# A DLRM tower on one core: ten tables by lookup in place of eleven, indices loaded into all partitions, and one tile's layers written ahead of the last dot products

## The chip, the core and the metric

The kernel runs on one core of one Trainium2 chip. The metric is the device time of one execution in microseconds (us). The core's engines work side by side and meet through semaphores: TensorE (PE in the profile, with its weight loads as PEld), VectorE (DVE), ScalarE (ACT), GpSimd (POOL), and SyncE (SP), which here only issues DMA transfers.

## The reference, cut to what matters

A batch of 512 samples has 128 dense features and 26 indices into 26 embedding tables whose rows have 128 float32 values. The tables have 1000, 1250, 12500 or 125000 rows.

```
e = stack([tbl_f[ids[:, f]] for f in range(26)], axis=1)        # 512 x 26 x 128
sd = einsum('bfd,bd->bf', e, dense)                             # 26 dot products with the dense row
ss = einsum('bfd,bgd->bfg', e, e); pairs = ss[:, iu, ju]        # 325 dot products of pairs
h = concat([dense, sd, pairs, dense], axis=1)                   # 512 x 607
h = maximum(h @ W_top1 + b_top1, 0)                             # 607 -> 512
h = maximum(h @ W_top2 + b_top2, 0)                             # 512 -> 256
y = h @ W_top3                                                  # 256 -> 1
```

## The kernel before, in words

The 26 rows of each sample and the dense row have to stand side by side in SBUF, transposed, as `embT[128 dims, 512 samples, 32 slots]`. Two ways lead there.

**By lookup.** The eleven tables of 1000 rows (`ONEHOT_TABLES`) are loaded whole (L226), 125 partitions by 8 chunks by 128 values. ScalarE writes each table rounded to fp32r as `high` (L330), VectorE writes the rest as `low` (L402) and, for each of 8 chunks, a `onehot` matrix of 125 rows by 512 samples by comparing the sample's index with the row's number (L394). TensorE multiplies: 16 matmuls of 512 columns per table (L485), eight with `high` and eight with `low`. ScalarE copies the result into its slot of `embT` (L347). For the comparison each partition needs the index less its own first row. The indices arrive as 32 rows (L373), are turned to fp16 (L377), and one small matmul per table (`spread_ids`, L458) spreads them over the partitions and subtracts the row's base; ScalarE copies its result to `ids_h` (L320). The matrix for that, `spread_f`, is loaded by SP and its lower part is zeroed by GpSimd (L261) before GpSimd's first gather. The last two tables (T9, T10) are computed for the first 256 samples ahead of the first dot products and for the other 256 behind them (L498).

**By gather.** The other 15 tables are read by index: GpSimd issues one indirect DMA per table and tile of 128 samples, 60 in all (L274), into `rows`. Through the tables' part a gather waits for `table_selected`, three gathers per table (`GATHERS_PER_TABLE`); from gather 40 on (`LATER_GATHERS`) nothing but the reuse of `rows` holds them, that is the transposes of the tile two before. TensorE transposes the gathered rows in batches of four (L520), ScalarE or VectorE places a batch into `embT` (L314, L387 through `place_batch`; which of the two by `PLACERS`).

**The four tiles.** For each tile of 128 samples TensorE computes the dot products with 64 matmuls (L540, `dots`), the two halves of `dots` are copied into `pairs` by ScalarE and VectorE (L314, L387, 16 copies each), and `pairs` and the dense features go through layer 1 (L567, L556), relu, layer 2 (L584), relu, layer 3 (L591).

The order of all engines is written out in one list, `STEPS` (L190): T table, T9.1 a late quarter of a table, A its placing, B2.1 batch 1 of tile 2 (transposes and placing), D dots, C copies in two halves, P the dense part of layer 1, L layer 1, R relu, M layer 2, H relu, Y layer 3, V result. Each engine walks the list and does its share of each step. So what stands in the list between two steps is what TensorE has to do while ScalarE or VectorE finish the first. The DMA issues of SP (L238 to L254) and of GpSimd have orders of their own.

Of the kernel before, what the change touches and what calls it, by code (L numbers as in the profile page):

```python
# [6 lines left out]
BATCH = 512  # L7
# [7 lines left out]
ONEHOT_TABLES = [0, 3, 4, 5, 7, 11, 15, 17, 18, 19, 21]  # L15
# [7 lines left out]
ID_ROWS = 32  # L23

# [4 lines left out]
ID_BUFFERS = 3  # L29
SLOTS = FEATURES + 1  # L30
# [23 lines left out]
def dlrm_tower(nc, gather_ids, onehot_ids, spread, tables, dense_t, w_pairs, w_dense, small, w2, identity,  # L54
# [13 lines left out]
    PAUSED_TABLES = range(2, 10)  # L68
    WARMING = 29
    WARMING_BETWEEN = 6  # L70
# [4 lines left out]
    with ctx:  # L75
# [14 lines left out]
        ids_i = sb("ids_i", [ID_ROWS, BATCH], I32)  # L90
        ids_f = sb("ids_f", [128, BATCH], F16)
        spread_f = sb("spread_f", [128, N_ONEHOT * ROW_PARTS], F16)
# [24 lines left out]
        relative = banks[2:4]  # L117
# [13 lines left out]
        spread_loaded = sem("spread_loaded")  # L131
        onehot_ids_loaded = sem("onehot_ids_loaded")
# [7 lines left out]
        ids_padded = sem("ids_padded")  # L140
        spread_padded = sem("spread_padded")
        ids_converted = sem("ids_converted")
        ids_spread = sem("ids_spread")
# [23 lines left out]
        def half(i):  # L167
            return CHUNKS[i] // 2
# [15 lines left out]
        def loads_of(i):  # L184
# [6 lines left out]
            T0 T1 B0.0 T2 T3 B0.1 T4 B0.2 T5 B0.3 T6 B1.0 T7 B1.1 T8 B1.2 T9.0 B1.3 T10.0 T9.1  # L191
            D0 C0.0 T9.2 T9.3 T9.4 A9 T10.1 T10.2 T10.3 T10.4 C0.1 P0 B2.0 A10
# [22 lines left out]
        MLP_LOADS = [(smalls[:, :], small), (wd[:, :, :], w_dense), (w2s[:, :, :], w2)]  # L215
# [6 lines left out]
        def _(sp):  # L222
# [16 lines left out]
            sp.dma_start(spread_f[0:ID_ROWS, :], spread).then_inc(spread_loaded, 16)  # L239
            for n, (first, last) in enumerate(parts(0)):  # L240
                load_rows(0, first, last, first_loaded[n])
            load_table(1)
            load_table(2)
            sp.dma_start(ident[:, :], identity).then_inc(ident_loaded, 16)
# [67 lines left out]
        def _(act):  # L312
# [60 lines left out]
            act.dma_start(ids_i[:, :], onehot_ids).then_inc(onehot_ids_loaded, 16)  # L373
            act.wait_ge(zeros_ready, 1)
            nc.scalar.activation(warmed[:, :], zeros[:, :], ACT.Identity)
            act.wait_ge(onehot_ids_loaded, 16)
            nc.scalar.copy(ids_f[0:ID_ROWS, :], ids_i[:, :]).then_inc(ids_converted, 1)  # L377
# [7 lines left out]
        def _(dve):  # L385
# [20 lines left out]
            def step(kind, t, i=0):  # L406
                if kind == "table" and i == 0:
# [9 lines left out]
                    if t + 1 == N_ONEHOT:  # L417
                        dve.wait_ge(mlp_loaded, MLP_LOADED)
# [17 lines left out]

            for first, last in ((ID_ROWS, 64), (64, 128)):
                nc.vector.memset(ids_f[first:last, :], 0.0).then_inc(ids_padded, 1)
            for n in range(2):
                make_onehot(0, half(0) * n, half(0) * (n + 1))  # L440
                split_low(0, n)
# [4 lines left out]
        def _(pe):  # L446
# [3 lines left out]
            def spread_ids(i):  # L450
                if i == 0:
                    pe.wait_ge(ids_padded, 2)
                    pe.wait_ge(spread_padded, 2)
                    pe.wait_ge(spread_loaded, 16)
                    pe.wait_ge(ids_converted, 1)
                if i >= len(relative):
                    pe.wait_ge(ids_relative, i - len(relative) + 1)
                nc.tensor.matmul(relative[i % 2][0:ROW_PARTS, :], spread_f[:, ROW_PARTS * i:ROW_PARTS * (i + 1)],  # L458
                                 ids_f[:, :], start=True, stop=True
                                 ).then_inc(ids_spread, 1)  # L460

# [4 lines left out]
            def step(kind, t, i=0):  # L466
                if kind == "table" and i == 0:
                    if 0 < t < N_ONEHOT - IDS_AHEAD:
                        spread_ids(t + IDS_AHEAD)
# [20 lines left out]
                    if t == 0:  # L490
                        spread_ids(IDS_AHEAD)
# [31 lines left out]
                elif kind == "dots":  # L523
# [3 lines left out]
                    if t == 0:  # L527
                        pe.wait_ge(dense_placed, 1)
                        pe.wait_ge(ids_relative, N_ONEHOT)
# [138 lines left out]
```

## Time and profile before

| what | us |
|---|---|
| median of 3 runs | 144.77 (143.99 to 144.93) |
| the profiled execution | 144.75 |
| its span, first to last instruction | 143.0 |
| PE busy | 107.7 (75%) |
| VectorE busy | 72.2 (50%) |
| ScalarE busy | 64.0 (45%) |
| GpSimd busy | 63.2 (44%) |
| idle time of VectorE ahead of L387, most of it waiting for the dots | 55.7 |
| PE idle ahead of L540 | 28.5 |

The page gives busy time by engine, the span in 40 slices of 3.6 us each, the chain of work that ended last, and the costliest groups of instructions. The profiled execution is 1.75 us longer than its span; the difference lies before the first and after the last instruction. Three stretches show in the slices: the tables (up to 54 us, all engines busy), a stretch from 56 to 90 us where only GpSimd is steadily busy and the TensorE clock granted falls to half, and the work of the four tiles from 90 us on.

### The profile page before, as it was taken

The numbers are of one execution on the slowest core, as the hardware profiler recorded it, in microseconds if no ns is written. First come the engines' busy times: TensorE is split into PE (matmuls) and PEld (weight loads), VectorE is DVE, ScalarE is ACT, GpSimd is POOL, SyncE is SP. The second block draws the span as 40 slices with busy tenths as digits, with TensorE's granted clock in tenths as the row PEclk, the third lists the DMA queues.
The fourth block names the chain that finished last, engine by engine and source line by source line (L and its number), as shares of the span: only waits on it lengthen the run. The fifth ranks groups of instructions, "written<-read, shape, count | busy, mean of one in ns | idle before, by whom it ended". The sixth has DMA issues, their size and how long they took to land.

```text
span 143.0 us, 2729 instructions
## 1 busy us (share of the span) xinstructions
PE 107.7 (75%) x1078; PEld 94.2 (66%) x1078; DVE 72.2 (50%) x192; ACT 64.0 (45%) x131; POOL 63.2 (44%) x66
## 2 busy tenths in 40 slices
PE   7999999999969864231211102899999999999894
PEld 7667888888848854111111001799999999999892
DVE  1399999999999950000000000084297099308401
ACT  6464778992999571000000000087368056508321
POOL 7878775775777577777777770000000000000000
PEclk9999999999999999955555555579999999999999
DMA  4899966799995112121111220000000000000000
GB/s 100 248 219 216 260 183 185 199 283 280 260 249 166 41 37 55 55 62 54 47 46 55 55 55 18 0 0 7 0 5 0 5 0 0 5 5 0 0 0 1
DMA packets 5030, 12.35 MB, mean 86 GB/s; under 512 B 1725, under 2 KB 1853, under 8 KB 5018
## 3 DMA queue, kind: packets, MB, share of 16 engines
q1 hardware_dynamic: 3050, 8.18, 20.6%
q0 software_dynamic: 1920, 3.94, 10.6%
q8 instruction: 8, 0.13, 0.4%
q10 hardware_dynamic: 48, 0.07, 0.1%
q14 instruction: 4, 0.03, 0.1%
HBM read 12.18 MB, written 0.00 MB: 85 GB/s over the span
## 4 chain that ended last, share of the span: by engine, by line
PE 62%; issue 21%; ACT 10%; DVE 4%; another core or an unknown queue 2%; ACTq 0%
PE dots L540 16%; PE dots L485 13%; PE hidden L567 8%; PE hidden L485 5%; ACT embT L347 4%; DVE pairs L387 3%; PE last_layers L464 3%; ACT embT L314 3%; PE turned L520 2%; PE dots L458 2%; PE hidden L584 2%; PE hidden L556 2%; PE last_layers L584 2%; PE last_layers L498 2%
## 5 line engine op out<-in xcount | busy, mean ns | idle before, releaser
L274 POOL DMA_INDIRECT rows<-tbl,gather_idx x60 | 60.5, 1009 | 21.8 <-issue 16.6
L387 DVE COPY pairs<-dots 31x128 f32<-31x128 f32 (+5 forms) x64 | 18.4, 287 | 55.7 <-PE dots L540 53.8
L540 PE MATMUL dots<-embT 128*64 128x54 f32 x512 | 22.8, 235 | 28.5 <-issue 27.8
L540 PEld LDWEIGHTS dots<-embT 128*64 128x64 f32 x512 | 20.2, 148 | 31.2 <-issue 31.0
L314 ACT COPY pairs<-dots 31x128 f32<-31x128 f32 (+5 forms) x64 | 16.1, 251 | 50.1 <-PE dots L540 48.7
L394 DVE TENSOR_SCALAR onehot<-ids_h 125x512 fp32r<-125x512 f16 x88 | 32.2, 427 | 4.1 <-issue 4.1
L485 PE MATMUL dots<-onehot,high 125*128 125x512 f32 (+1 forms) x64 | 23.0, 382 | 0.0
L485 PE MATMUL dots<-onehot,low 125*128 125x512 f32 (+1 forms) x64 | 21.9, 367 | 0.4 <-issue 0.4
L330 ACT CAST high<-table 125x1024 fp32r<-125x1024 f32 (+1 forms) x12 | 11.8, 982 | 8.1 <-DMA table<-tbl 5.1
L402 DVE TENSOR_TENSOR low<-table,high 125x512 fp32r<-125x512 f32 x22 | 15.1, 685 | 0.3
L567 PE MATMUL hidden<-pairs,wp 128*128 128x128 f32 x112 | 13.5, 277 | 0.4 <-DVE pairs L387 0.4
L485 PEld LDWEIGHTS dots<-onehot,low 125*128 125x128 f32 x64 | 11.9, 188 | 2.5 <-issue 0.4
L485 PEld LDWEIGHTS dots<-onehot,high 125*128 125x128 f32 x64 | 12.0, 188 | 2.4 <-DVE onehot L394 0.5
L567 PEld LDWEIGHTS hidden<-pairs,wp 128*128 128x128 f32 x112 | 12.9, 192 | 0.8 <-ACT pairs L314 0.5
L485 PE MATMUL hidden<-onehot,high 125*128 125x512 f32 x24 | 9.8, 410 | 0.0
L485 PE MATMUL hidden<-onehot,low 125*128 125x512 f32 x24 | 9.4, 390 | 0.0
L347 ACT COPY embT<-dots 128x512 f32<-128x512 f32 (+1 forms) x8 | 8.0, 1002 | 0.8 <-remote 0.8
L320 ACT CAST ids_h<-dots 125x512 f16<-125x512 f32 x11 | 6.8, 620 | 2.2 <-issue 1.9
L314 ACT COPY embT<-turned 128x512 f32<-128x512 f32 x6 | 6.6, 1095 | 1.6 <-PE turned L520 1.1
L520 PE MATMUL turned<-ident,rows 128*128 128x128 f32 x39 | 6.0, 274 | 0.0
L464 PE MATMUL last_layers<-zeros 128*128 128x128 f16 x47 | 5.1, 289 | 1.0 <-DVE zeros L435 1.0
L366 ACT ACTIVATE h<-hidden 128x256 f32<-128x256 f32 x7 | 2.5, 382 | 7.4 <-PE hidden L567 7.4
(54 smaller groups left out, 110.3 us busy)
## 6 DMA issues: line engine op xcount, KB each, us to landing
table<-tbl SPq DMA_DIRECT2D x10, 448.0 KB
wp<-w_pairs SPq DMA_DIRECT2D x2, 512.0 KB
rows<-tbl,gather_idx POOLq DMA_INDIRECT x60
table<-tbl SPq DMA_DIRECT2D x10, 52.0 KB
wd<-w_dense SPq DMA_DIRECT2D x1, 512.0 KB
w2s<-w SPq DMA_DIRECT2D x1, 512.0 KB
table<-tbl SPq DMA_DIRECT2D x2, 224.0 KB
denseT<-dense_t SPq DMA_DIRECT2D x1, 256.0 KB
```

What stands on the lines that cost most here:

```text
L274: pool.indirect_dma_start(out=rows[:, t % 2, n, :], out_offset=None, in_=tables[GATHERED_TABLES[n]][:, :], in_offset=bass.IndirectOffsetOn ...
L314: return nc.scalar.copy(dst, src)
L330: nc.scalar.copy(high[i % STAGES][:, first:last, :], table[i % TABLE_BUFFERS][:, first:last, :]).then_inc(high_ready, 1)
L347: nc.scalar.copy(embT[:, samples, TABLE_SLOT[t]], selected[t % STAGES][:, samples]).then_inc(table_placed, 1)
L387: return nc.vector.tensor_copy(dst, src)
L394: nc.vector.tensor_scalar(onehot[i % STAGES][:, c, :], ids_h[:, i % ID_BUFFERS, :], float(c), None, ALU.is_equal).then_inc(onehot_ready, 1)
L402: nc.vector.tensor_tensor(low[i % STAGES][:, first:last, :], table[i % TABLE_BUFFERS][:, first:last, :], high[i % STAGES][:, first:last, : ...
L464: nc.tensor.matmul(last_layers[:, 0:128], zeros[:, :], zeros[:, :], start=True, stop=True)
L485: last = nc.tensor.matmul(selected[t % STAGES][:, samples], part[t % STAGES][:, c, :], onehot[t % STAGES][:, c, samples], start=(part is h ...
L520: last = nc.tensor.transpose(transposes_of(n)[:, m, :], rows[:, t % 2, BATCH_T * i + m, :], ident[:, :])
L540: last = nc.tensor.matmul(dots[64 * h:64 * (h + 1), g, 0:2 * SLOTS], embT[:, s:s + 2, :].rearrange("p u s -> p (u s)"), embT[:, s:s + 2, 0 ...
L567: last = nc.tensor.matmul(hidden_block(t, m), wp[:, c, cols(m)], pairs[:, t % 2, c, :], start=False, stop=(c == PAIR_CHUNKS - 1), skip_gro ...
```

## The change

- One table (21) goes from lookup to gather: ten tables by lookup, 16 gathered, 64 gathers in four full batches of four per tile. `LATER_GATHERS` is 37 where it was 40.
- No spreads: the indices of each table are read by DMA into all 128 partitions (256 KB each, ten loads, three buffers), and ScalarE subtracts the row base in the same instruction that makes `ids_h` (a bias from `first_row`). The matrix `spread_f`, its load, its zeroing on GpSimd, and the eleven matmuls L458 are gone. The warming matmuls are 44 in one run where they were 29 and three times 6.
- SP's order: each table's load has the next table's indices ahead of it; the weights, which stood between the loads of the last tables, follow the last table. `wd` has a semaphore of its own.
- The list `STEPS`: batches B2.2 and B2.3 one place later, and in the third tile L2.1, Y1, M2 and H2 ahead of the last batch B3.3 and the last dots D3; Y2 ahead of L3.

TensorE's order around the last dots, before: from batch 1 of tile 3 (`turned`, then `hidden<-denseT` of P2) to the first block of layer 1 of tile 3.

```order
L520 MATMUL turned<-ident,rows 128x128 x4
L556 MATMUL hidden<-denseT,wd 128x128 x4
L584 MATMUL last_layers<-h,w2s 128x128 x4
L584 MATMUL hidden<-h,w2s 128x128 x4
L520 MATMUL turned<-ident,rows 128x128 x4
L520 MATMUL dots<-ident,rows 128x128 x3
L567 MATMUL hidden<-pairs,wp 128x128 x8
L540 MATMUL dots<-embT 64x54 x64
L591 MATMUL last_layers<-h,smalls 1x128 x2
L567 MATMUL hidden<-pairs,wp 128x128 x8
L556 MATMUL hidden<-denseT,wd 128x128 x2
```

The same place in the changed kernel.

```order
L502 MATMUL turned<-ident,rows 128x128 x4
L536 MATMUL hidden<-denseT,wd 128x128 x4
L566 MATMUL last_layers<-h,w2s 128x128 x4
L566 MATMUL hidden<-h,w2s 128x128 x4
L502 MATMUL turned<-ident,rows 128x128 x4
L549 MATMUL hidden<-pairs,wp 128x128 x16
L573 MATMUL last_layers<-h,smalls 1x128 x2
L566 MATMUL last_layers<-h,w2s 128x128 x4
L566 MATMUL hidden<-h,w2s 128x128 x4
L502 MATMUL dots<-ident,rows 128x128 x4
L521 MATMUL dots<-embT 64x54 x64
```

The last batch (`dots<-ident,rows`) stood ahead of half a layer 1 and the dots; now it stands directly ahead of the dots, and layers 1, 2 and 3 of earlier tiles stand ahead of it.

SP's order at the start, before:

```order
L238 DMA gather_idx<-gather_ids 128x60
L239 DMA spread_f<-spread 32x1375
L226 DMA table<-tbl 112x512
L226 DMA table<-tbl 13x512
L226 DMA table<-tbl 112x512
L226 DMA table<-tbl 13x512
L226 DMA table<-tbl 112x1024
L226 DMA table<-tbl 13x1024
```

and in the changed kernel:

```order
L237 DMA gather_idx<-gather_ids 128x64
L219 DMA table<-tbl 112x512
L219 DMA table<-tbl 13x512
L219 DMA table<-tbl 112x512
L219 DMA table<-tbl 13x512
L230 DMA ids_b<-onehot_ids 128x512
L219 DMA table<-tbl 112x1024
L219 DMA table<-tbl 13x1024
```

The first table moves one issue up; an index load of 128 partitions by 512 stands ahead of each later table.

```diff
-ONEHOT_TABLES = [0, 3, 4, 5, 7, 11, 15, 17, 18, 19, 21]
+ONEHOT_TABLES = [0, 3, 4, 5, 7, 11, 15, 17, 18, 19]
...
-    PAUSED_TABLES = range(2, 10)
-    WARMING = 29
-    WARMING_BETWEEN = 6
+    PAUSED_TABLES = range(2, 9)
+    WARMING = 44
...
-            D1 C1.0 B2.1 B2.2 L0.0 L0.1 R0.0 R0.1 C1.1 P1 B2.3 M0 H0
-            D2 Y0 C2.0 V0 B3.0 L1.0 L1.1 R1.0 R1.1 C2.1 B3.1 P2 M1 H1 B3.2 B3.3 L2.0 R2.0
-            D3 Y1 C3.0 V1 L2.1 R2.1 C3.1 P3 M2 H2
-            L3.0 R3.0 Y2 V2 L3.1 R3.1 M3 H3 Y3 V3""".split()]
+            D1 C1.0 B2.1 L0.0 L0.1 R0.0 R0.1 C1.1 P1 B2.2 M0 H0 B2.3
+            D2 Y0 C2.0 V0 B3.0 L1.0 L1.1 R1.0 R1.1 C2.1 B3.1 P2 M1 H1 B3.2 L2.0 R2.0 L2.1 R2.1 Y1 V1 M2 H2 B3.3
+            D3 C3.0 C3.1 P3 Y2 V2
+            L3.0 R3.0 L3.1 R3.1 M3 H3 Y3 V3""".split()]
...
+            def load_ids(i):
+                if i >= RAW_BUFFERS:
+                    sp.wait_ge(ids_relative, i - RAW_BUFFERS + 1)
+                sp.dma_start(ids_b[:, i % RAW_BUFFERS, :], onehot_ids[i, :].partition_broadcast(128)
+                             ).then_inc(ids_loaded[i % RAW_BUFFERS], 16)
...
-            load_table(3)
-            load_table(4)
-            sp.dma_start(denseT[:, :], dense_t).then_inc(dense_loaded, 16)
-            load_table(5)
-            for i in range(6, N_ONEHOT):
+            for i in range(TABLE_BUFFERS, N_ONEHOT):
+                if i + 1 < N_ONEHOT:
+                    load_ids(i + 1)
                 load_table(i)
-                if i - 6 < len(MLP_LOADS):
-                    load_weights(i - 6)
+                if i == 4:
+                    sp.dma_start(denseT[:, :], dense_t).then_inc(dense_loaded, 16)
+            sp.dma_start(wd[:, :, :], w_dense).then_inc(wd_loaded, 16)
+            for n in range(len(MLP_LOADS)):
+                load_weights(n)
...
-            for start, end in ((ID_ROWS, 64), (64, 128)):
-                nc.gpsimd.memset(spread_f[start:end, :], 0.0).then_inc(spread_padded, 1)
...
-                act.wait_ge(ids_spread, i + 1)
+                act.wait_ge(ids_loaded[i % RAW_BUFFERS], 16 * (i // RAW_BUFFERS + 1))
...
-                nc.scalar.copy(ids_h[:, i % ID_BUFFERS, :], relative[i % 2][0:ROW_PARTS, :]).then_inc(ids_relative, 1)
+                nc.scalar.activation(ids_h[:, i % ID_BUFFERS, :], ids_b[0:ROW_PARTS, i % RAW_BUFFERS, :], ACT.Identity,
+                                     bias=first_row[:, 0:1]).then_inc(ids_relative, 1)
...
-                        dve.wait_ge(mlp_loaded, MLP_LOADED)
+                        dve.wait_ge(wd_loaded, 16)
```

## Rows read from the trace of the kernel before

**Rows 1.** The page's second part: busy tenths in 40 slices of 3.6 us.

```profile
DVE  1399999999999950000000000084297099308401
POOL 7878775775777577777777770000000000000000
PEclk9999999999999999955555555579999999999999
```

**Rows 2.** Busy time by stretch: us, PE, PEld, DVE, ACT, POOL busy (count), granted clock, DMA share, GB/s.

```profile
7.00:53.60 46.60, 43.44 (x220) 35.53 (x218) 44.74 (x109) 35.89 (x44) 33.16 (x33) 1.00 0.73 199
54.30:55.80 1.50, 1.38 (x40) 1.28 (x40) 0.00 (x0) 0.00 (x0) 1.06 (x2) 1.00 0.16 44
55.80:85.60 29.80, 5.60 (x36) 4.07 (x36) 0.00 (x0) 0.00 (x0) 22.62 (x24) 0.58 0.19 54
85.60:90.30 4.70, 1.19 (x4) 0.72 (x4) 0.00 (x0) 0.00 (x0) 0.04 (x1) 0.50 0.05 14
```

**Rows 3.** The chain that ended last, in order of time: start, us, what.

```profile
53.65 0.59 ACT embT L347
...
54.38 1.38 PE dots L540 x40
...
90.31 2.82 PE dots L540 x48
...
98.75 3.87 PE dots L540 x128
...
124.49 3.90 PE dots L540 x128
...
128.41 0.28 DVE pairs L387
```

**Rows 4.** The timeline of GpSimd: start, us, instruction [idle before it].

```profile
3.44 1.09 POOL L274 DMA_INDIRECT rows<-tbl,gather_idx  x1 [0.16 <-issue]
...
83.45 0.95 POOL L274 DMA_INDIRECT rows<-tbl,gather_idx  x1 [0.31 <-issue]
84.70 0.94 POOL L274 DMA_INDIRECT rows<-tbl,gather_idx  x1 [0.30 <-issue]
```

**Rows 5.** The timeline of the DMA issues of SP, tables 8 and 10.

```profile
29.28 0.76 SPq L226 DMA_DIRECT2D table<-tbl  x2
...
37.41 0.76 SPq L226 DMA_DIRECT2D table<-tbl  x2
```

**Rows 6.** DMA queues in the window 7.0 to 53.6 us: packets, MB, share of 16 engines.

```profile
q1 hardware_dynamic: 2413, 7.07, 54.4%
```

**Rows 7.** The timeline of PE around the last dots.

```profile
122.54 1.95 PE L567 MATMUL hidden<-pairs,wp 128*128 128x128 f32 x16
124.42 3.94 PE L540 MATMUL dots<-embT 128*64 128x54 f32 x128
128.29 0.60 PE L591 MATMUL last_layers<-h,smalls 128*1 128x128 f32 x4
128.82 2.05 PE L567 MATMUL hidden<-pairs,wp 128*128 128x128 f32 x16
130.71 0.61 PE L556 MATMUL hidden<-denseT,wd 128*128 128x128 f32 x4
131.15 0.61 PE L556 MATMUL turned<-denseT,wd 128*128 128x128 f32 x4
131.60 1.06 PE L584 MATMUL last_layers<-h,w2s 128*128 128x128 f32 x8
132.49 1.06 PE L584 MATMUL hidden<-h,w2s 128*128 128x128 f32 x8
133.93 2.02 PE L567 MATMUL hidden<-pairs,wp 128*128 128x128 f32 x16 [0.38 <-DVE pairs L387]
135.89 0.60 PE L591 MATMUL last_layers<-h,smalls 128*1 128x128 f32 x4
```

**Rows 8.** The timeline of VectorE: a placing of a batch, and the result's copy.

```profile
120.54 1.06 DVE L387 COPY embT<-turned 128x512 f32<-128x512 f32 x1
...
130.99 0.28 DVE L432 COPY wd<-last_layers 1x128 f32<-1x128 f32 x1
```

More of the change, by code:

```diff
@@ L29 @@
 ID_BUFFERS = 3
+RAW_BUFFERS = 3
 SLOTS = FEATURES + 1
@@ L51, with dlrm_tower @@
 PAIR_COPIES += [(0, 1, 8, 5, 3, 14), (3, 0, 19, 1, 4, 23), (3, 0, 5, 1, 4, 7), (1, 0, 14, 1, 4, 19)]
-def dlrm_tower(nc, gather_ids, onehot_ids, spread, tables, dense_t, w_pairs, w_dense, small, w2, identity,
+def dlrm_tower(nc, gather_ids, onehot_ids, row_base, tables, dense_t, w_pairs, w_dense, small, w2, identity,
                out):
@@ L89, in dlrm_tower @@
         ident = sb("ident", [128, 128])
-        ids_i = sb("ids_i", [ID_ROWS, BATCH], I32)
-        ids_f = sb("ids_f", [128, BATCH], F16)
-        spread_f = sb("spread_f", [128, N_ONEHOT * ROW_PARTS], F16)
+        ids_b = sb("ids_b", [128, RAW_BUFFERS, BATCH], I32)
+        first_row = sb("first_row", [ROW_PARTS, 1])
         ids_h = sb("ids_h", [ROW_PARTS, ID_BUFFERS, BATCH], F16)
@@ L130, in dlrm_tower @@
         ident_loaded = sem("ident_loaded")
-        spread_loaded = sem("spread_loaded")
-        onehot_ids_loaded = sem("onehot_ids_loaded")
+        rows_loaded = sem("rows_loaded")
+        ids_loaded = [sem(f"ids_loaded{i}") for i in range(RAW_BUFFERS)]
+        wd_loaded = sem("wd_loaded")
         first_loaded = [sem(f"first_loaded{i}") for i in range(2)]
@@ L213, in placed_by @@
             return sum(batch_placer(b) == engine for b in range(n))
-        MLP_LOADS = [(smalls[:, :], small), (wd[:, :, :], w_dense), (w2s[:, :, :], w2)]
+        MLP_LOADS = [(smalls[:, :], small), (w2s[:, :, :], w2)]
         MLP_LOADS += [(wp[:, c:last, :], w_pairs[:, c:last, :]) for c, last in ((0, 2), (2, PAIR_CHUNKS))]
@@ L435, in _ @@
             nc.vector.memset(zeros[:, :], 0.0).then_inc(zeros_ready, 1)
[L437 to L441, printed above, removed]
+            make_onehot(0, 0, half(0) + 2)
+            split_low(0, 0)
+            make_onehot(0, half(0) + 2, CHUNKS[0])
+            split_low(0, 1)
             for s in STEPS:
@@ L597, in _ @@
             warm(WARMING)
-            for i in range(IDS_AHEAD):
-                spread_ids(i)
-                warm(WARMING_BETWEEN)
             for s in STEPS:
@@ L634 @@
     padded = np.concatenate([w1, np.zeros((1, HIDDEN1), w1.dtype), bias])
-    spread = np.zeros((ID_ROWS, N_ONEHOT * ROW_PARTS), np.float16)
-    for i in range(N_ONEHOT):
-        spread[i, ROW_PARTS * i:ROW_PARTS * (i + 1)] = 1.0
-        spread[N_ONEHOT, ROW_PARTS * i:ROW_PARTS * (i + 1)] = np.arange(0, -ONEHOT_ROWS[i], -CHUNKS[i])
+    row_base = np.arange(0, -ROW_PARTS * CHUNKS[0], -CHUNKS[0], dtype=np.float32).reshape(ROW_PARTS, 1)
+    assert len(set(CHUNKS)) == 1
     order = np.arange(BATCH).reshape(-1, 2, TILE // 4).transpose(0, 2, 1).reshape(-1)
     ids = ids[order]
-    onehot_ids = np.zeros((ID_ROWS, BATCH), np.int32)
-    onehot_ids[0:N_ONEHOT] = ids[:, ONEHOT_TABLES].T
-    onehot_ids[N_ONEHOT] = 1
     arrays = {
         "gather_ids": ids[:, GATHERED_TABLES].reshape(TILES, TILE, N_GATHERED).transpose(1, 0, 2),
-        "onehot_ids": onehot_ids,
-        "spread": spread,
+        "onehot_ids": ids[:, ONEHOT_TABLES].T,
+        "row_base": row_base,
         "dense_t": np.asarray(inputs["r_dense_features"]).T,
@@ L663 @@
     out = nc.dram_tensor("out", (1, BATCH), mybir.dt.float32, kind="ExternalOutput").ap()
-    dlrm_tower(nc, aps["gather_ids"], aps["onehot_ids"], aps["spread"], [aps[f"tbl_{f}"] for f in range(FEATURES)], aps["dense_t"], aps["w_pairs"], aps["w_dense"],
+    dlrm_tower(nc, aps["gather_ids"], aps["onehot_ids"], aps["row_base"], [aps[f"tbl_{f}"] for f in range(FEATURES)], aps["dense_t"], aps["w_pairs"], aps["w_dense"],
                aps["small"], aps["w2"], aps["identity"], out)
```

39 lines of the change are left out of this document (10 added, 29 removed).

## The prediction

> **What bounds the kernel now.** I read the slices first: VectorE is at nine tenths through the tables, then at zero for ten slices, while GpSimd stays at seven tenths and the granted clock falls to half [rows 1]. The busy time by stretch says what that hole is [rows 2]: from 55.8 to 85.6 us TensorE executes 36 records of the first tile's dots, ScalarE and VectorE nothing, GpSimd 24 gathers. The chain of waits gives the same from its side [rows 3]: the first dots start at 54.38, right behind the last placing of a table; 40 of their 128 records go by in 1.38 us, the last 48 take 2.82 us from 90.31 on, and the 40 between them spread over 34 us. The same 128 records take 3.87 us in the second tile and 3.90 us in the last. So the first dots cost 93.1 - 54.4 = 38.7 us where they need 3.9: a stall of **34.8 us**, a quarter of the time. There is no semaphore in that row of 64 matmuls, so the stall is not a wait that the program wrote, and the profile names no releaser. Before it the tables are bounded by VectorE: 44.74 us busy of 46.6 [rows 2], one table each 4.06 us (29.28 to 37.41 is two tables) [rows 5]. Behind it TensorE is in the chain without a hole from 90.3 to 128.4, and then the copies of the last dots, layers and results follow to 143.0.
>
> A second chain runs beside all this: 60 gathers from 3.44 to 85.64, in the end one each 1.25 us [rows 4]. It would set the end if the stall were not there, since the last batch needs the last gather.
>
> **The change part by part.** The sum is made against the profiled execution, 144.75 us, of which 143.0 is the span and 1.75 lies around it; the median, 144.77, is the same.
>
> *One table less.* The tables' part loses 4.06 us [rows 5]. TensorE's eleven small matmuls were beside VectorE's bound and bring nothing by themselves.
>
> *The indices by DMA.* Ten loads of 256 KB, 2.6 MB, come to the tables' part; 0.5 MB of table 21 leaves it, and the weights (2 MB) move behind it. The queue of SP moved 7.07 MB with 54.4% of 46.6 us, that is 25.4 us or 279 GB/s of full use [rows 6]. A table then needs 512 KB and 256 KB of indices, 2.8 us of each 4.06, with the gathers beside it some 3.6: hidden, without much room. At the start it is not hidden: the third table stands behind three index loads (786 KB) in place of 64 and 86 KB, 0.64 MB or 2.3 us at that rate, less 0.45 for the issue of `spread_f` that is gone. Bounds: 0 and 5 us (if each later table lost 0.3 too); I take +1.5. So the first dots start at 54.4 - 4.06 + 1.5 = **51.8**.
>
> *GpSimd.* Its zeroing goes, so that its first gather starts some 0.3 us earlier; four gathers more at 1.25 us are +5.0 [rows 4]. Last gather: **+4.7**, record end at 90.3, landed about 1.3 us later (DMA is at 0.05 in the stretch from 85.6 on [rows 2]), so 91.6.
>
> *The last dots moved back.* Ahead of them stand now the other half of layer 1 (128.82 to 130.71, 1.9 us), layer 3 of tile 1 (0.53) and layer 2 (131.60 to 133.38, 1.8) [rows 7]. They were free before, under the copies of the last dots, and are on the path now: +4.2. The last batch's placing by VectorE, 1.06 us and two semaphore steps, 1.25 in all [rows 8], was under layer 1; now it stands bare ahead of the dots: +1.25. The same for batch B2.3 ahead of the third tile's dots, where layer 2 covered it: +1.25. Two of the four added transposes lie here, 0.22. Behind the last dots the result's copy, 0.3 with its gap, leaves VectorE's row of copies [rows 8], and layer 3 (135.89 to 136.41, 0.53) leaves the place between the blocks of layer 1 [rows 7]: -0.84. Sum of the tail where TensorE has no wait: 4.2 + 1.25 + 1.25 + 0.22 - 0.84 = **+6.1**. The order pays only where TensorE would wait for the last gather anyway.
>
> So everything hangs on the stall. If it stays, the kernel pays for four more gathers or for the tail; if it goes, 34.8 us go, and the gather chain becomes the bound.
>
> **The forecast: the stall goes.** For it: 33 gathers run beside the tables with DMA at 0.73, and TensorE is 43.4 of 46.6 us busy [rows 2]; 40 records of the dots go at full pace with a gather in flight; three other rows of dots have none of it. So neither the gathers nor the small matmuls alone make it; it takes a coincidence, which another start, other buffers and another instruction stream may not repeat. The Trainium skill, SBUF — State Buffer, section "SBUF: two separate sides", says that engine ports and DMA ports are separate and that TensorE never waits there for anyone. By that rule gathers can't hold TensorE and their number does not matter to it. The trace agrees for the tables' stretch; for 55.8 to 90.3 it shows a TensorE that is held by something.
>
> Then: dots 51.8 to 55.7; the second tile's dots 5.6 us behind that (93.1 to 98.7 before [rows 3]), 61.3; from there to the last dots 25.7 us before (98.7 to 124.4) and 6.9 more now (all of the tail's items but the -0.84), 93.9. Batch B3.2 needs gather 59, landed at 91.6 - 5.0 = 86.6, and its place in this row is 85.8: +0.8. The last gather at 91.6 is in time for its place, 92.9. Last dots at 94.7, the end 18.6 - 0.84 = 17.8 later: 112.5, and 1.75 around: **114 us**. Its own range is 110 (nothing lost at the start, the gathers a little quicker) to 122 (DMA short by 5 us, and the clock: below).
>
> **Rivals.**
>
> *The stall stays and ends with the gathers: 155.5 us, slower.* Its place is the first dots, its price the full gather chain. For it: the four records between 85.6 and 90.3, behind GpSimd's last gather at 85.64, come at twice the pace of the stretch before, and full pace is back at 90.31, so the end of the stall is near the end of the gathers. Against it: nothing of it is seen beside the first 33 gathers. Then full pace returns at 90.3 + 4.7, the dots end at 97.8, and the tail costs 6.1 more: 144.75 + 4.7 + 6.1. It decides as soon as GpSimd's 20 or more unheld gathers behind the tables are enough to hold TensorE, whatever the build.
>
> *The stall stays with its length, 148.3 us, slower.* It starts with the dots, 2.6 us earlier: 144.75 - 2.6 + 6.1. Nothing in the rows sets a length; it gets less.
>
> *The stall shrinks or moves, about 125 to 146.* If VectorE is still busy with `wd` and the memset when the dots start, more of them may pass before the slow pace begins (40 of 128 passed now). Small chance.
>
> *The clock falls under the last copies: +2 on any of these.* Before, TensorE had 5 us of work under the copies of the last dots; now it has the dense part and one layer 3, 1.4 us, and some 4 us of nothing. The granted clock is 0.58 over the 29.8 us from 55.8 on [rows 2], so it fell from 2.4 to 1.2 GHz some 5 us into the stretch, after TensorE had run a few records at a time with gaps between. 48 records at half clock took 2.82 us against 1.45 of the second tile's [rows 3], so layers 1 and 2 of the last tile, 5.7 us, would lose about 2 before the clock is back. The Trainium skill, TensorE: Matmul & The Clock Gate, Part 1, says that the slow clock is the default and activity releases it. By that the gap is a risk, which the sum leaves out and the range takes in.
>
> **How the numbers follow.** Stall gone 0.50, stays to the end of the gathers 0.30, stays with its length 0.12, shrinks 0.08. Forecast 114. A range that leaves out no more than 2 in 10 must hold the first two: from 110 to 157 (155.5 and some of the clock's 2). Faster by over 1% is the first case and most of the last, 0.56; within 1%, which is about what a measurement tells here, 0.04; slower the second and third with a bit of the last, 0.40.
>
> **What would show it.** Right: the first tile's 128 records in about 4 us from 50 to 54 on, no stretch of VectorE at zero longer than a few us, the clock high through, the last batch's transposes released by the last gather near 92. The tail: last dots to the end 17.8 us. Wrong: the first dots still slow. Then their end against GpSimd's last gather tells the first rival (about 7.5 us behind it, as now: 93.1 and 85.6) from the second (38.7 us behind their start). If tables take over 4.4 us each, with ScalarE waiting for `ids_b` or `table`, the estimate of the index loads was wrong.

## The result

The changed kernel takes 161.42 us (median of ten runs, 160.19 to 165.81) where the kernel before takes 144.77 (ten runs): a ratio of 1.112, 95% interval 1.108 to 1.116. Four of the ten, those of 162.88 us and more, fell in a slower state of the chip, and the ratio goes by the other six. The forecast was 114, its range 110 to 157. The stall did not go. It stayed, began inside the first dots and ended 5 us behind the gathers. The profiled execution took 159.56 us.

The page of the changed kernel, its slices of 3.9 us each; they answer to [rows 1]:

```profile
span 157.8 us, 2657 instructions
...
DVE  0389979999899000000000000833851970217401
...
POOL 0677758775778577777777720000000000000000
PEclk9969999999998778555555555699999999999869
```

VectorE's hole is twelve slices long now, GpSimd works through the first ten of them, and the clock falls again near the end (8, 6). Busy time by stretch, with the columns of [rows 2]:

```profile
7.00:50.00 43.00, 37.31 (x169) 29.15 (x170) 40.49 (x100) 29.92 (x36) 31.68 (x31) 0.96 1.00 255
56.00:90.00 34.00, 9.81 (x96) 7.62 (x96) 0.00 (x0) 0.01 (x1) 25.73 (x28) 0.56 0.19 53
```

In 34 us TensorE executes 96 records, 59 of them in the first 4 us; 28 gathers are issued, the DMA engines are at 0.19. The first row is new too: DMA is at 1.00 through the tables, where it was at 0.73.

The timeline of TensorE and of GpSimd in the changed kernel (start, us, engine, line, operation, records; in brackets the idle time ahead and what ended it):

```profile
56.73 3.20 PE L521 MATMUL dots<-embT 128*64 128x54 f32 x55
60.43 0.30 PE L521 MATMUL dots<-embT 128*64 128x54 f32 x3 [0.49 <-issue]
...
96.30 0.25 PE L521 MATMUL dots<-embT 128*64 128x54 f32 x1 [0.45 <-issue]
96.99 1.97 PE L521 MATMUL dots<-embT 128*64 128x54 f32 x32 [0.45 <-issue]
...
104.77 3.94 PE L521 MATMUL dots<-embT 128*64 128x54 f32 x128
...
117.58 3.94 PE L521 MATMUL dots<-embT 128*64 128x54 f32 x128 [1.15 <-issue]
...
132.03 2.05 PE L549 MATMUL hidden<-pairs,wp 128*128 128x128 f32 x16 [0.47 <-ACT h L366]
...
134.98 1.16 PE L566 MATMUL last_layers<-h,w2s 128*128 128x128 f32 x8 [0.37 <-DVE wd L432]
...
138.62 3.94 PE L521 MATMUL dots<-embT 128*64 128x54 f32 x128 [1.15 <-issue]
...
147.81 2.71 PE L549 MATMUL hidden<-pairs,wp 128*128 128x128 f32 x16 [3.63 <-DVE pairs L387]
150.31 2.93 PE L549 MATMUL turned<-pairs,wp 128*128 128x128 f32 x16
```

```profile
4.76 1.08 POOL L273 DMA_INDIRECT rows<-tbl,gather_idx  x1 [4.32 <-DMA gather_idx<-gather_ids]
...
91.00 0.94 POOL L273 DMA_INDIRECT rows<-tbl,gather_idx  x1 [0.30 <-issue]
```

The last record of a gather ends at 91.94 and full pace is back at 96.99, 5.05 us behind it; before it was 85.64 and 90.31 [rows 3, 4]. The difference of the two profiled executions is 14.8 us (spans 157.8 and 143.0), and it adds up by place: second dots 6.1 us later (104.8 and 98.7), third 1.3 more (12.8 us behind them, 11.5 before), last 6.8 more (21.0 and 14.2), the end 0.6 more (19.2 and 18.6). The first 6.1 is the gather chain: it starts 1.3 us later and has four more gathers of 1.25.

### The profile page after: what moved, and what is told of

It reads as the page before. It is cut to its first block, busy times and chain, and to the rows that moved or that the text cites. A ratio compares the mean times of both kernels' runs of the same rounds, so it can differ in the third digit from the quotient of the medians.

```text
span 157.8 us, 2657 instructions
## 1 busy us (share of the span) xinstructions
PE 109.7 (70%) x1052; PEld 95.6 (61%) x1052; DVE 68.5 (43%) x180; ACT 62.0 (39%) x127; POOL 65.1 (41%) x68
## 4 chain that ended last, share of the span: by engine, by line
PE 47%; issue 29%; POOL 12%; DVE 6%; DMA 3%; another core or an unknown queue 1%; ACT 1%
PE dots L521 15%; POOL rows L273 12%; PE hidden L549 9%; PE dots L469 8%; DMA rows<-tbl,gather_idx 3%; DVE pairs L387 3%; PE last_layers L566 2%; PE turned L502 2%; PE hidden L566 2%; PE last_layers L480 2%; PE turned L549 2%; PE hidden L536 2%; DVE onehot L394 2%; PE hidden L480 1%
## 5 line engine op out<-in xcount | busy, mean ns | idle before, releaser
L273 POOL DMA_INDIRECT rows<-tbl,gather_idx x64 | 64.9, 1014 | 26.6 <-issue 18.0
L521 PE MATMUL dots<-embT 128*64 128x54 f32 x512 | 24.2, 241 | 32.2 <-issue 32.2
L521 PEld LDWEIGHTS dots<-embT 128*64 128x64 f32 x512 | 21.3, 155 | 35.3 <-issue 35.2
L394 DVE TENSOR_SCALAR onehot<-ids_h 125x512 fp32r<-125x512 f16 x80 | 29.6, 429 | 5.4 <-issue 5.4
L549 PE MATMUL hidden<-pairs,wp 128*128 128x128 f32 x112 | 14.2, 285 | 4.1 <-DVE pairs L387 3.6
L330 ACT CAST high<-table 125x1024 fp32r<-125x1024 f32 (+1 forms) x11 | 10.6, 972 | 12.0 <-DMA table<-tbl 9.5
L402 DVE TENSOR_TENSOR low<-table,high 125x512 fp32r<-125x512 f32 x20 | 13.7, 687 | 2.5 <-issue 2.3
L469 PE MATMUL hidden<-onehot,high 125*128 125x512 f32 (+1 forms) x24 | 8.5, 366 | 0.0
L319 ACT ACTIVATE ids_h<-ids_b,first_row 125x512 f16<-125x512 int32 x10 | 7.1, 714 | 3.3 <-DMA first_row<-row_base 2.2
L469 PE MATMUL hidden<-onehot,low 125*128 125x512 f32 (+1 forms) x24 | 8.2, 354 | 0.0
L502 PEld LDWEIGHTS turned<-ident,rows 128*128 128x128 f32 x40 | 4.8, 146 | 3.2 <-issue 2.2
```

The costliest lines, as they stand in the source:

```text
L273: pool.indirect_dma_start(out=rows[:, t % 2, n, :], out_offset=None, in_=tables[GATHERED_TABLES[n]][:, :], in_offset=bass.IndirectOffsetOn ...
L319: nc.scalar.activation(ids_h[:, i % ID_BUFFERS, :], ids_b[0:ROW_PARTS, i % RAW_BUFFERS, :], ACT.Identity, bias=first_row[:, 0:1]).then_inc ...
L330: nc.scalar.copy(high[i % STAGES][:, first:last, :], table[i % TABLE_BUFFERS][:, first:last, :]).then_inc(high_ready, 1)
L394: nc.vector.tensor_scalar(onehot[i % STAGES][:, c, :], ids_h[:, i % ID_BUFFERS, :], float(c), None, ALU.is_equal).then_inc(onehot_ready, 1)
L402: nc.vector.tensor_tensor(low[i % STAGES][:, first:last, :], table[i % TABLE_BUFFERS][:, first:last, :], high[i % STAGES][:, first:last, : ...
L469: last = nc.tensor.matmul(selected[t % STAGES][:, samples], part[t % STAGES][:, c, :], onehot[t % STAGES][:, c, samples], start=(part is h ...
```

## The experiments

All kernels are the one before with one edit, unless it says otherwise. Each ratio is against the kernel before, run beside it.

### Which of the gathers, the instruction and the other engines it is

**Gathers kept from the first dots** (`hold`).

```diff
-    HELD_BY_DOTS = {}
+    HELD_BY_DOTS = {35: 1}
```

> The kernel before, with gather 35 and all behind it held until the first tile's dots are done. Theory G (GpSimd's running gathers hold TensorE's small matmuls): nothing is gathered in the first dots, so their 128 records take 3.9 to 5 us from about 54 on; the 25 gathers left then run from 58 to about 90, and either the second tile's dots are slow in their turn (total near 145) or, if only many small matmuls with nothing else suffer, the total is 112 to 120. Theory F (the position in TensorE's instruction stream makes the stall): the first dots stay slow for about 34 us and the total is over 165, since the gathers start only behind them. Theory I (the idle ScalarE and VectorE make it): as F, the first dots stay slow.

140.57 us, ratio 0.973 (0.966 to 0.980). The timeline of TensorE, then of GpSimd:

```profile
54.17 3.94 PE L540 MATMUL dots<-embT 128*64 128x54 f32 x128 [1.51 <-issue]
...
63.36 0.82 PE L540 MATMUL dots<-embT 128*64 128x54 f32 x21 [0.38 <-DVE pairs L387]
64.52 0.34 PE L540 MATMUL dots<-embT 128*64 128x54 f32 x4 [0.35 <-issue]
...
94.09 4.09 PE L540 MATMUL dots<-embT 128*64 128x54 f32 x71 [0.35 <-issue]
```

```profile
58.89 0.94 POOL L274 DMA_INDIRECT rows<-tbl,gather_idx  x1 [5.00 <-PE dots L540]
```

With no gather beside them the first dots take 3.94 us in place of 38.7, with the same instructions and data. The stall moves to the second dots, some 5 us behind the gather at 58.89, and ends 4 us behind the last. So gathers hold TensorE. The clock does not: in the kernel before it is granted in full (1.00) from 55.8 to 60.0 us, and TensorE executes 14 records in those 4.2 us.

**The late table halves ahead of the first dots** (`late_first`).

```diff
-            D0 C0.0 T9.2 T9.3 T9.4 A9 T10.1 T10.2 T10.3 T10.4 C0.1 P0 B2.0 A10
+            T9.2 T9.3 T9.4 A9 T10.1 T10.2 T10.3 T10.4 A10 D0 C0.0 C0.1 P0 B2.0
```

> The kernel before, with the second halves of tables 9 and 10 (28 matmuls of 256 columns) computed ahead of the first dots, not behind them. Theory G: the 28 matmuls take 3.4 us as large matmuls do beside gathers, and then the dots stall to about 5 us behind GpSimd's last gather: total within 2 us of 144.8, a little less. Theory F: the stall comes at the same count of instructions, that is partly in the 28 matmuls. Theory I: ScalarE places tables while the 28 matmuls run, so the stall begins behind that, with the dots; total the same.

146.8 us, ratio 1.016 (1.009 to 1.024). The 28 matmuls of 256 columns pass, the dots start at 56.09 and are slow from 56.7 until 90.07, where the last 85 records run on.

**32 more matmuls at the start** (`shift64`): `WARMING = 29` becomes 61.

> The kernel before, with 32 more warming matmuls at the start, that is 64 more instructions ahead of everything on TensorE. Theory G: the first matmul of table 0 is later by up to 3 us, the dots start later by as much, and full pace comes at the same time as before, 90 us, with GpSimd's last gather; total 144 to 147. Theory F: the slow records are other ones of the 128 (64 instructions earlier, so that nearly all dots are behind or in front of the slow place), and the length of the stall changes by 10 us or more.

150.1 us, ratio 1.039 (1.033 to 1.045), above the 144 to 147 expected: with the tables the gathers come 5 us later too. The dots start at 59.72 and have 34 fast records; full pace is back at 95.58, behind a last gather that ends at 90.74. The stall keeps to the gathers, not to a place in the instruction stream.

**ScalarE kept busy** (`act_busy`): 24 activations between the tables and its first copy of dots.

> The kernel before, with 24 small activations of about 0.3 us each on ScalarE (into a buffer of its own) while TensorE computes the first dots. Theory I: the dots run at full pace as long as ScalarE is busy, about 7 us, so they end by 59 and the total falls by 20 us or more. Theories G and F: no change of the stall, total 144 to 146.

145.43 us, ratio 1.005 (1.000 to 1.010); slow from 55.3 on, while ScalarE was busy until 58. An idle ScalarE is not the condition.

**Gathers kept from all dots but the last** (`hold_each`): `HELD_BY_DOTS = {35: 1, 39: 2, 45: 3}`.

> The kernel before, with the gathers held at three places: 35 to 38 run behind the first tile's dots, 39 to 44 behind the second's, 45 to 59 behind the third's, so that no gather runs while TensorE computes any tile's dots. Theory G1 (running gathers stall the dots alone, not the 128-column matmuls of the layers): each tile's dots take 3.9 to 4.5 us, the third's end near 80, the 15 gathers behind it end near 100, and the total is 118 to 124. Theory G2 (gathers stall any long run of small matmuls, the layers too): the dots are quick but layer 1 of tiles 0 and 1 takes tens of us beside gathers, total 135 or more.

140.36 us, ratio 0.966 (0.958 to 0.974). All four rows of dots run without the stall, and still most of the gain is missing. Some of it is waits for the gathers (5.27 and 6.09 us). The rest is this, in the timelines of TensorE and ScalarE:

```profile
98.16 5.38 PE L567 MATMUL hidden<-pairs,wp 128*128 128x128 f32 x32
103.38 0.60 PE L520 MATMUL turned<-ident,rows 128*128 128x128 f32 x4
103.81 1.06 PE L556 MATMUL hidden<-denseT,wd 128*128 128x128 f32 x8
112.74 0.55 PE L584 MATMUL last_layers<-h,w2s 128*128 128x128 f32 x1 [7.87 <-ACT h L366]
```

```profile
112.21 0.66 ACT L366 ACTIVATE h<-hidden 128x256 f32<-128x256 f32 x2 [19.33 <-remote]
```

Layer 1 is through by 103.5, but ScalarE, which waits for just that, starts at 112.21, behind the last gathers (issued until 109.3). So it isn't only that TensorE's instructions are held: by the trace, what waits for a finished one goes on 8.7 us late too.

### The tail and the tables apart

Each of these three was executed twice.

**The new order of the tail in the kernel before** (`before_newtail`): the rows D1 to L3 of `STEPS` from the changed kernel.

> The kernel before, with the changed order of steps from the second tile's dots on (B2.2 and B2.3 later; L2.1, Y1, M2, H2 ahead of B3.3 and D3; Y2 ahead of L3), nothing else changed. If the tail costs what the trace of the changed kernel shows: +1.2 ahead of the third dots, +6.7 ahead of the last, +0.6 behind them (the clock's fall included), so 152 to 154. By the sum of the prediction +5.9: 150.7.

154.75 us, ratio 1.065 (1.053 to 1.076), which is +9.4 us.

**The old order in the changed kernel** (`after_oldtail`).

> The changed kernel with the old order of steps from the second tile's dots on. The mirror of the run above: 161.4 less 8.3 is 153 if the tail's cost is its own and adds to the rest; the first dots end where they end in the changed kernel, about 99 us.

152.27 us, ratio 1.047 (1.036 to 1.059): 9.1 us below the changed kernel by the medians. In the traces, from the start of the second dots to the end, the new order takes 8.8 us more than the old one in the kernel before (53.1 and 44.3) and 8.6 in the changed one (53.0 and 44.5).

**Ten tables and 64 gathers alone** (`ten_spread`): indices by the small matmuls, old tail.

> The kernel before with ten tables and 64 gathers, spreads and weights' places as before, old tail. Theory G (the stall ends with the gathers): GpSimd's last gather ends at 85.6 + 5.0 = 90.6, the first dots at 98, total 144.8 + 5.0 + 0.2 = 150. If the index loads of the changed kernel cost nothing of their own this would equal the run with the old tail; theory D (the loads at the start hold the gather indices back by 1.3 us) puts it 1.3 us or more below it.

152.07 us, ratio 1.046 (1.035 to 1.057). The same as the kernel above within the measurement, so loading the indices over all partitions costs nothing that shows in the end: what is late at the dots' start vanishes in the stall. The loss is thus some 7 us for one table turned into gathers, and 9 for the tail. TensorE's timeline ahead of the first dots, which start at 55.12:

```profile
51.74 1.11 PE L521 MATMUL last_layers<-ident,rows 128*128 128x128 f32 x4 [2.91 <-DMA rows<-tbl,gather_idx]
```

These are the transposes of batch B1.3. VectorE's work for the tables had ended at 46.3; it was gather 32, issued from 49.22 to 50.17, that TensorE waited for.

### An idle VectorE: a condition that fell

In every stall so far VectorE had been idle. I took that for the condition.

**Work for VectorE beside the first dots** (`dve_two_inputs`: 12 subtractions of 128x512; `dve_one_input`: 18 comparisons with one fp16 input).

```diff
+                if t == 0 and engine == 1:
+                    for n in range(12):
+                        eng.wait_ge(filler_done, max(1, n))
+                        nc.vector.tensor_tensor(spare[:, n % 2, :], filler_in[:, :], filler_in[:, :], ALU.subtract).then_inc(filler_done, 1)
```

> The kernel before, with 12 subtractions of 128x512 float32 on VectorE (two SBUF inputs, into a spare buffer), one after the other, while TensorE computes the first dots; about 8 us of work. Theory V (gathers hold TensorE only while VectorE is idle, as it is in every stall seen and in no stretch without one): the first dots take 3.9 us and end near 58.5, the total falls by about 30 us, or the stall moves to the second tile's dots and ends with the gathers, total near 141. Theory G alone (VectorE does not matter): the stall starts within 3 us of the dots' start and ends 5 us behind the last gather, total 145 to 147.

> The same with 18 comparisons of 128x512 float16 on VectorE (the form of the one-hot instructions, one input), about 7 us of work. If theory V holds and any work on VectorE is enough: as the run with two inputs. If V holds only for instructions that read two inputs: the stall stays as it is, total 145 to 147. Theory G alone: the same, 145 to 147.

142.35 us, ratio 0.983 (0.972 to 0.994), and 142.77 us (two executions, 140.57 and 144.98, no interval). TensorE and GpSimd of the first:

```profile
55.12 5.49 PE L548 MATMUL dots<-embT 128*64 128x54 f32 x128 [1.40 <-ACT embT L354]
```

```profile
53.30 6.32 POOL L277 DMA_INDIRECT rows<-tbl,gather_idx  x1 [0.30 <-issue]
59.92 0.95 POOL L277 DMA_INDIRECT rows<-tbl,gather_idx  x1 [0.30 <-issue]
```

The first row looks like proof. GpSimd's rows say otherwise: one gather took 6.32 us in place of 0.94, as long as VectorE's work lasted (6.04 us in the run with one input). The filling had stopped the gathers, so these runs repeat `hold` and say nothing of VectorE. The Trainium skill, GPSIMD Engine Reference, section "Specifications", has GpSimd's SBUF interfaces shared with VectorE, with contention where VectorE runs a two-port mode or reads two inputs from SBUF. The trace agrees for these two runs, with the 6.32 and 6.04 us.

**The same work in each wait of VectorE for dots** (`filled_before`: 14, 8, 6 and 6 subtractions).

> The kernel before with subtractions of 128x512 on VectorE (0.6 us each, into a spare buffer) in each of its waits for the dots: 14, 8, 6 and 6 of them for the four tiles. Theory V (gathers hold TensorE only while VectorE is idle): no dots are slow, the first end at 60, the second's at 70, the third's near 81, the last wait for the last gather near 92, total 112 to 120, below both kernels. If the stall also comes in the shorter idle times of VectorE inside the layers: some us lost in each, 120 to 130. Theory G alone: 141 or more.

142.13 us, ratio 0.984 (0.980 to 0.988). VectorE, TensorE and GpSimd:

```profile
65.22 4.99 DVE L304 TENSOR_TENSOR spare<-filler_in 128x512 f32<-128x512 f32 x8
...
99.34 2.55 DVE L396 COPY pairs<-dots 31x128 f32<-31x128 f32 x8 [29.13 <-PE dots L550]
```

```profile
65.33 2.42 PE L550 MATMUL dots<-embT 128*64 128x54 f32 x47 [2.21 <-DVE pairs L396]
68.28 0.46 PE L550 MATMUL dots<-embT 128*64 128x54 f32 x3 [0.52 <-issue]
68.99 0.25 PE L550 MATMUL dots<-embT 128*64 128x54 f32 x1 [0.25 <-issue]
```

```profile
53.39 7.52 POOL L278 DMA_INDIRECT rows<-tbl,gather_idx  x1 [0.30 <-issue]
...
67.64 0.94 POOL L278 DMA_INDIRECT rows<-tbl,gather_idx  x1 [0.30 <-issue]
```

The first filling stopped a gather again (7.52 us). The second did not stop the gathers (0.94 us each, one 1.12), though its instructions read two inputs as well; VectorE was busy until 70.2, and the dots were slow from 67.8 on. VectorE's idleness is not the condition. The same filling in the changed kernel (`filled_after`) needed more SBUF than there is and gave no result.

**Gathers that don't wait for tables** (`free_gathers`): `LATER_GATHERS = 0`.

> The kernel before, whose gathers no longer wait for tables, so they run one behind the other from 3.4 us on (about 1.35 us each beside the table stage), the last ends near 78 instead of 85.6. If an idle VectorE is what lets the gathers hold TensorE, the table stage stays as it is and the stall ends near 83: 136 to 139. If gathers that run without a wait hold TensorE by themselves, the stall shows in the table stage too (from about 10 us on), and the dots start much later than 54: over 145.

146.27 us, ratio 1.006 (1.002 to 1.009). The stall now stands in the middle of the tables (TensorE, then VectorE):

```profile
20.20 0.39 PE L485 MATMUL hidden<-onehot,low 125*128 125x512 f32 x1
22.35 0.39 PE L485 MATMUL hidden<-onehot,high 125*128 125x512 f32 x1 [1.76 <-issue]
23.77 0.47 PE L485 MATMUL hidden<-onehot,low 125*128 125x512 f32 x1 [1.03 <-issue]
```

```profile
44.88 0.76 DVE L394 TENSOR_SCALAR onehot<-ids_h 125x512 fp32r<-125x512 f16 x2 [22.99 <-remote]
```

VectorE had worked until 21.9; TensorE was slow from 20.6 on, behind thirteen gathers in a row of 1.36 us each. VectorE and ScalarE stand for over 20 us, SP issues no load from 22.1 to 48.4, and all go on when GpSimd has to wait behind its gather of 41.06 (42.0 to 46.6 us). What VectorE waits for by the program is the end of the second table's matmuls (`table_selected`) and ScalarE's fifth `ids_h`; by the trace these were done at 15.0 and 19.6 us, before VectorE stopped at 21.9. So either such signals were on their way for 25 us, or VectorE was held itself. The tables' part has no hold in the kernel before, so the pauses that `table_selected` gives to the gathers are what protects it there (31 gathers in 45.9 us, 1.48 each on the mean).

### The pace of the gathers: the cause

**At most some six gathers not landed** (`capped`): at each third gather of a batch GpSimd waits until the batch ahead has landed.

> The kernel before, with GpSimd waiting, at the third gather of each batch from number 31 on, until all gathers of the batch ahead have landed: at most some six gathers can be issued and not landed, where before nothing kept GpSimd's sequencer from queueing all that are left. If the gathers queued ahead hold TensorE, the dots run at full pace: 114 to 120. If the gathers themselves do, it stays at 144 to 147 with the stall from about 56 to 91.

145.67 us, ratio 0.999 (0.996 to 1.002), slow from 63.4 to 91.3. A queue of gathers ahead on GpSimd is not it.

**Gathers further apart** (`paced`, `paced_320`, `paced_160`: memsets of 480, 320 and 160 columns).

```diff
+        pace = sb("pace", [128, 7, 480], F16)
...
+                    if k >= PACED_FROM:
+                        quarter, column = divmod(k - PACED_FROM, 7)
+                        nc.gpsimd.memset(pace[32 * quarter:32 * (quarter + 1), column, :], 0.0)
                     pool.indirect_dma_start(
```

`PACED_FROM` is 33. VectorE stays as idle as before.

> The kernel before, with a GpSimd memset of 32x480 f16 (about 0.45 us) ahead of each gather from number 33 on; VectorE stays idle. Reread, the runs with work on VectorE had one gather of 6 to 7.5 us beside that work, so there the gathers were stopped as well, and they don't tell an idle VectorE from gathers that run free. If the pace of the gathers (one in 1.25 us without a break) is what holds TensorE, a pitch of about 1.7 us frees the dots: 128 first dots in about 4 us, last gather near 98, time 124 to 128. If it is that VectorE is idle, or that gathers run at all, the stall stays and ends with the later gathers: 155 to 158.

> The kernel before with memsets of 32x320 f16, pitch about 1.45 to 1.5 us. From the onsets so far (about 4 gathers at 1.25 us, about 12 at 1.37 us in the run without waits for tables) an estimate of mine puts the pitch from which nothing piles up at 1.42 us. Then no stall, last gather near 91.5, 119 to 123. If it takes more than 1.5 us, a stall comes late: 125 to 145.

> The kernel before with memsets of 32x160 f16, pitch about 1.3 us: below 1.42 us, so the stall comes back, later than at 55.8, and lasts nearly until the last gather at 88: 138 to 147. If any work of GpSimd between gathers breaks the hold, whatever its length, 116 to 121.

| memset, columns | one gather each | first dots | second dots | last gather ends | time (ratio, interval) |
|---|---|---|---|---|---|
| none | 1.25 us | 38.7 us | 3.9 us | 85.6 | 144.8 |
| 160 | 1.36 | 37.6 | 3.9 | 88.5 | 143.96 (0.989, 0.985 to 0.993) |
| 320 | 1.50 | 11.0 | 11.0 | 92.1 | 129.31 (0.896, 0.888 to 0.904) |
| 480 | 1.63 | 6.1 | 5.2 | 96.1 | **122.66** (0.841, 0.839 to 0.843) |

Of the widest, GpSimd and then TensorE:

```profile
55.97 0.95 POOL L279 DMA_INDIRECT rows<-tbl,gather_idx  x1 [0.16 <-issue]
56.91 0.52 POOL L278 MEMSET pace<- 32x480 f16 x1
57.60 0.95 POOL L279 DMA_INDIRECT rows<-tbl,gather_idx  x1 [0.17 <-issue]
```

```profile
57.34 6.07 PE L545 MATMUL dots<-embT 128*64 128x54 f32 x128 [0.97 <-issue]
69.26 4.05 PE L545 MATMUL dots<-embT 128*64 128x54 f32 x109 [0.97 <-DVE pairs L392]
73.70 0.79 PE L545 MATMUL dots<-embT 128*64 128x54 f32 x19 [0.38 <-issue]
...
100.39 3.94 PE L545 MATMUL dots<-embT 128*64 128x54 f32 x128
```

And TensorE in `paced_320`:

```profile
55.07 0.42 PE L545 MATMUL dots<-embT 128*64 128x54 f32 x7 [0.33 <-issue]
...
58.06 4.29 PE L545 MATMUL dots<-embT 128*64 128x54 f32 x39 [0.30 <-issue]
```

Spacing the gathers by 0.38 us more with useless work takes 23 us off the kernel (122.66, and 145.67 beside it; the table's first row is from the first comparison): what sets the hold is how closely GpSimd's gathers follow one another. That there is a memset between them is not enough, since the one of 160 columns frees nothing. The hold does not end at one spacing. At 1.50 us the dots take 11.0 us in two rows of dots, 6 to 9 records each 0.74 us over a good part of them; at 1.25 us it is a few records each 0.7 to 2.8. Part of these times is the clock: it was 0.50 from 58.0 to 63.9 us in `paced_320` and 0.61 in the first dots of the widest spacing, whose 6.1 us are therefore not all hold; its second dots took 5.2 at a clock of 1.00. From the two onsets, my estimate had been that nothing piles up above 1.42 us; `paced_320` refuted it. With the spacing the gather chain is the bound, as the prediction had it for a kernel without the stall: the last gather ends at 96.1, the last dots start at 100.4, the end of the span is 18.5 us behind that.

**The same in the changed kernel** (`paced_after`: 352 columns, one gather each 1.52 us).

> The changed kernel with a GpSimd memset of 32x352 f16 ahead of each gather from number 33 on (pitch about 1.5 us; SBUF has no room for 480 columns). If the paced gathers hold nothing here either, its last gather ends near 52.7 + 31 x 1.5 = 99, and the end comes some 21 to 24 us behind it, as gathers then bound the last tile: 121 to 126, so nearly all of the change's loss is the stall and what it moves. If the changed kernel's loss lies in its tail, it stays over 140; if 1.5 us is still too close, the stall comes back: over 150.

139.28 us, ratio 0.960 (0.953 to 0.968), between the two forecasts: 22 us less than without, and 10.0 more than `paced_320` at nearly the same pace.

```profile
92.63 2.19 PE L526 MATMUL dots<-embT 128*64 128x54 f32 x67 [1.16 <-issue]
94.98 0.39 PE L526 MATMUL dots<-embT 128*64 128x54 f32 x6 [0.15 <-issue]
...
111.11 2.05 PE L554 MATMUL hidden<-pairs,wp 128*128 128x128 f32 x16 [0.47 <-ACT h L371]
...
117.70 3.94 PE L526 MATMUL dots<-embT 128*64 128x54 f32 x128 [1.15 <-issue]
```

Here the third dots too are held, 8.0 us, since the gathers run until 99.9; in `paced_320` they come behind the gathers and take 3.94. They end 1.9 us later than there, the stretch to the last dots is 6.8 us longer (17.1 and 10.3) and the end 0.6. So the tail is a loss of its own that the stall did not make, and the lookup turned into gathers doesn't pay: the first dots start no earlier (55.4, and 52.9 in `paced_320`; in runs whose front is that of the kernel before this start lies between 52.9 and 57.3).

## Why the prediction was wrong

**The step that failed is "The forecast: the stall goes".** It took the stall for a coincidence of start, buffers and instruction stream. It is none: it came back in each kernel whose gathers follow each other at 1.25 us, in the changed kernel and in the other starts and orders of `late_first`, `shift64` and `ten_spread`. The rival that ends with the gathers was the one that happened, and its test in the prediction named it: the first dots ended 7.0 us behind the last gather (99.0 and 91.9; the rule said about 7.5). The argument against it was that the first 33 gathers held nothing. The rows had the difference: those were 33 in 46.6 us, 1.41 each [rows 2], with waits for tables in between, the later ones 1.25 without a break [rows 4], and I did not compare the two. That the three later rows of dots had no stall spoke for nothing either: the last gather ended at 85.64, and they start at 98.7 and behind. DMA's share misled me too: 0.73 where nothing was held, 0.19 where all was.

The Trainium skill, SBUF — State Buffer, section "SBUF: two separate sides", has TensorE wait for no one there. `hold` and the paced runs contradict that for a kernel with gathers, if SBUF is where they meet, which no run here shows: the same 128 records took 38.7 us beside gathers 1.25 us apart, 11.0 at 1.50, 3.94 without gathers.

Term by term of the rival's sum, 155.5:

- **Gathers, +4.7 forecast, +6.3 measured.** The four gathers are 5.0, as said. The start was taken 0.3 us earlier and is 1.3 later (4.76): the first gather waits for its indices until then.
- **Dots' start 51.8 forecast, 56.7 measured**, 6.4 us behind 54.4 - 4.06, outside the bounds of 0 and 5. What failed first is the gain of 4.06: batch B1.3 stands ahead of the first dots and needs gather 32 now, where it needed gather 30, and the sum left that path out. `ten_spread` has no index loads, and its dots start at 55.1, behind a wait of 2.91 us for these rows. What the index loads add shows in DMA at 1.00, in 9.5 us of ScalarE's waits for tables, and in VectorE's table work, which ends at 49.7 in place of 46.3; at the dots' start it is 1.6 us, within what that start varies. It moved nothing in the result, since the end of the stall goes by the gathers; `ten_spread` and `after_oldtail` are equal within the measurement.
- **Tail, +6.1 forecast, 8.7 measured** (1.3 + 6.8 + 0.6), and 8.6 and 8.8 in the traces of the two runs that change the tail alone. The work put ahead of the last dots and the bare placings (gaps of 1.15 us ahead of the third and last dots) are as priced. Missing were the waits that the moved work brings along: 0.47 us for ScalarE's relu and 0.37 for VectorE's result, since the cover between them is gone. Behind the last dots -0.84 was forecast and +0.6 came: the rival of the falling clock. TensorE has 3.63 us of nothing there, and the layer's blocks take 2.71 and 2.93 us in place of 2.05, that is 1.5 us.

Together 144.75 + 6.1 + 8.7 = 159.6, which is the profiled execution. That 155.5 had a chance of 0.30 and 157 as the range's end was too narrow on its own terms: the clock's 2 us were counted and the bounds of the tail were not.

**What stays open** is what gathers and TensorE share. It isn't DMA bandwidth (0.19), the clock, SBUF traffic of VectorE or ScalarE (both idle in the stall), the queue ahead on GpSimd or the instructions' place. It also holds back engines that wait for finished work (`hold_each`, `free_gathers`), lasts 4 to 5 us behind the last gather at 1.25 us a gather, and takes some 5 us at 1.25, about 17 at 1.36, to begin. That looks like something that piles up, but this is argued, not shown. The mean distance alone doesn't tell it either: at 1.48 us with pauses the large matmuls of the tables were not held, at 1.50 without a pause the dots were, and whether the pauses or the kind of matmul make that difference was not tried. Nor was a pause without work in place of the memset, or how the engines come by their instructions and signals meanwhile.

## What to carry to other kernels

Where TensorE is idle with no releaser in the profile, lay the starts of GpSimd's indirect DMAs beside it: if they follow each other without a pause, space them by some work of GpSimd before anything else is reordered. Here 0.38 us more from one gather to the next was worth 23 us, more than any change of tables or order. Before moving work ahead of a wait, list what covered it where it stood, and what TensorE does in the gap that it leaves.

A run that "confirms" a condition has to be read on every engine: the filling of VectorE did free the dots, and only GpSimd's row showed that it had stopped the gathers.

## What the runs showed of the hardware

- Gathers issued at 1.25 us slow TensorE to a few records each 0.7 to 2.8 us, and what waits for its finished work goes on 8.7 us late (`hold_each`); at 1.63 us 128 dots take 5 to 6 us, at 1.50 us 11.0, part of it at the lower clock, and 3.94 without gathers.
- The tables' part is not immune: with 1.36 us a gather and no pause, TensorE executed 15 records from 20.6 to 46.6 us; VectorE and ScalarE stood until 44.9 and SP's loads until 48.4.
- VectorE working without a break (12 subtractions of 128x512, or 18 comparisons from fp16) stopped one gather for 6.3 and 6.0 us, and 14 subtractions one for 7.5; the next such stretch, 8 subtractions, let all gathers pass.
- The clock granted over the long stalls was 0.51 (`shift64`) to 0.60 (`free_gathers`) on the mean; it was 1.00 in the first 4.2 us of the stall of the kernel before and fell behind that.
